# Graph network on one core: loops written out, and the first edge stage scatters complete sums plainly

## What was changed

`turns` and `weave` lose their hardware loops: every place is now written out in the program, in the same order of work, with constants in the place of registers. This holds for all stages and for all engines that use them.

In the first edge stage, the accumulating scatter becomes a plain one. Its index is a column of `sidx`, which holds the target node at the last slot of a run and an index out of bounds elsewhere; such rows are skipped. The copy of the index on ScalarE (`out_slot`) and its semaphore are gone. A run that goes over from one partition to the next must now be complete when it is written: each `res` is also stored to a new table `resd` in DRAM by the SP engine, `lead` is gathered from it at the end, and a second matmul with `LFn` adds its share before the last scatter.

```diff
 def turns(eng, count, ring, stages, step=None, per=0, start=0, tail=()):
-    ...
-    for i in range(first, first + peel):
-        for k in range(ring):
-            whole(i, k, True)
-    with eng.Fori(first + peel, count // ring) as i:
-        ...
-        for k in range(ring):
-            whole(i, k, False)
-    ...
+    places = max([count + lag for _, lag in stages] + [at + 1 for at, _ in tail])
+    for place in range(start, places):
         for f, lag in stages:
+            if start <= place - lag < count:
+                f(*divmod(place - lag, ring))
+        for at, f in tail:
+            if at == place:
+                f()

 def weave(eng, stages, step=None, tail=()):
-    with eng.Fori(start, end) as r:
-        ...
+    places = max([offset + stride * count for _, offset, stride, _, count, _ in stages] + [at + 1 for at, _ in tail])
+    for place in range(places):
         for f, offset, stride, first, count, _ in stages:
+            j, left = divmod(place - offset, stride)
+            if left == 0 and 0 <= j < count:
+                f(*divmod(first + j, RG))

-def scatter_add(pool, table, idx, src):
-    return pool.indirect_dma_start(table, bass.IndirectOffsetOnAxis(idx, 0), src, None, compute_op=ALU.add)
+def scatter(pool, table, idx, src):
+
+    return pool.indirect_dma_start(table, bass.IndirectOffsetOnAxis(idx, 0), src, None, bounds_check=NPAD - 1, oob_is_err=False)

+            @block.sync
+            def _(sp):
+                rows = K["resd"].rearrange("(p t) d -> t p d", t=T)
+
+                def keep(i, k):
+                    sp.wait_ge(s_res, upto(i, k))
+                    sp.dma_start(rows[RING * i + k], res[:, k, :]).then_inc(s_resst[k], 16)
+
+                turns(sp, T, RING, [(keep, 0)])

                 def put(i, k):
-                    pool.wait_ge(s_oslot, i * RING + (k + 1))
                     pool.wait_ge(s_res, upto(i, k))
-                    pool.sem_inc(s_go, 1)
-                    scatter_add(pool, target, out_slot[:, k, :], res[:, k, :]).then_inc(s_put[k], 16)
+                    scatter(pool, target, K["sidx"][:, RING * i + k:RING * i + k + 1], res[:, k, :]).then_inc(s_put[k], 16)

                 turns(pool, T, RING, [(fetch, 0), (put, RING)])
                 for k in range(RING):
+                    pool.wait_ge(s_resst[k], 16 * ITERS)
+                gather(pool, lead[:, :], K["resd"], K["lead_idx"][:, :]).then_inc(s_lead, 16)
+                for k in range(RING):
                     pool.wait_ge(s_put[k], 16 * (ITERS + 1))
                 pool.wait_ge(s_fin, 1)
-                scatter_add(pool, target, K["fin_idx"][:, :], fin[:, :]).then_inc(s_finput, 16)
+                scatter(pool, target, K["last_sidx"][:, :], fin[:, :]).then_inc(s_finput, 16)

# VectorE, result()
                     v.wait_ge(s_put[k], 16 * i + 16)
+                    if i:
+                        v.wait_ge(s_resst[k], 16 * i)

# TensorE
-                pe.matmul(psF[:, 0:D], K["LL"][:, :], res[:, RING - 1, :], start=True, stop=True).then_inc(s_finp, 1)
+                pe.wait_ge(s_lead, 16)
+                pe.matmul(psF[:, 0:D], K["LL"][:, :], res[:, RING - 1, :], start=True, stop=False)
+                pe.matmul(psF[:, 0:D], K["LFn"][:, :], lead[:, :], start=False, stop=True).then_inc(s_finp, 1)

# ScalarE, take()
-                    act.wait_ge(s_put[k], 16 * i + 16)
-                    act.copy(out_slot[:, k, :], K["scat_idx"][:, bass.ds(i * RING + k, 1)]).then_inc(s_oslot, 1)
```

More of the change, by code:

```diff
@@ L109, in build @@
         K["home_pre"] = [dram(f"home_pre{n}", (U + 1, P, 2 * w)) for n, w in enumerate(WIDE)]
+        K["resd"] = dram("resd", (P * T, D))
         K["loc"] = nc.dram_tensor("loc", (NPAD + (T + 1) * P, 1), I32).ap()
@@ L393, in turns @@
 def turns(eng, count, ring, stages, step=None, per=0, start=0, tail=()):
[L397 to L402, removed]
-        for f, lag in stages:
-            back, slot = divmod(k - lag, ring)
-            if not edge or start <= ring * (i + back) + slot < count:
-                f(i + back, slot)
-    for i in range(first, first + peel):
-        for k in range(ring):
-            whole(i, k, True)
-    with eng.Fori(first + peel, count // ring) as i:
-        if step:
-            step.loop(i - (first + peel), int(per * ring))
-        for k in range(ring):
-            whole(i, k, False)
[L416 to L424, removed]
+    places = max([count + lag for _, lag in stages] + [at + 1 for at, _ in tail])
+    for place in range(start, places):
+        for f, lag in stages:
+            if start <= place - lag < count:
[3 more added lines that the diff above has]
+                f()
 def prime(eng, *sems):
@@ L445, in tile_upto @@
     return PER * RG * i + (PER * b + t + 1 + PER * RG)
-BODY = 8
 def weave(eng, stages, step=None, tail=()):
-    def whole(r, q, edge):
+    places = max([offset + stride * count for _, offset, stride, _, count, _ in stages] + [at + 1 for at, _ in tail])
+    for place in range(places):
         for f, offset, stride, first, count, _ in stages:
[L457 to L469, removed]
-    with eng.Fori(start, end) as r:
[L471 to L482, removed]
+            j, left = divmod(place - offset, stride)
+            if left == 0 and 0 <= j < count:
+                f(*divmod(first + j, RG))
+        for at, f in tail:
+            if at == place:
+                f()
 def gather(pool, dst, table, idx):
@@ L516, in edges @@
         prime_tile = sb("prime", [P, RING, 4])
-        slot, out_slot = sb("slot", [P, RING, 2], I32), sb("oslot", [P, RING, 1], I32)
+        slot = sb("slot", [P, RING, 2], I32)
         xs = sb("xs", [P, RING, X + W])
@@ L520, in edges @@
         accT, res = sb("accT", [D, RING, P]), sb("res", [P, RING, D])
-        fin = sb("fin", [P, D])
+        fin, lead = sb("fin", [P, D]), sb("lead", [P, D])
         junk, logit, att = sb("junk", [P, RING, 2 * D]), sb("logit", [P, RING]), sb("attv", [P, RING])
@@ L527, in edges @@
         s_put = [K["dma_sem"](f"{tag}_put{k}") for k in range(RING)]
-        s_finput = K["dma_sem"](f"{tag}_finput")
+        s_finput, s_lead = K["dma_sem"](f"{tag}_finput"), K["dma_sem"](f"{tag}_lead")
+        s_resst = [sem(f"resst{k}") for k in range(RING)]
         s_slot = sem("slot")
-        s_oslot = sem("oslot")
         s_logit, s_att = sem("logit"), sem("att_s")
```

## What the kernel has to compute

```python
# layer 0
xs, xd = x[src], x[dst]
att = sigmoid(xs @ W_att[:d] + xd @ W_att[d:] + b_att)
messages = (xs @ W_msg + b_msg) * att
aggregated = segment_sum(messages, dst, num_segments=num_nodes)
gi = aggregated @ W_ih.T + b_ih          # a GRU cell over all nodes follows
...
x = layernorm(x + layer0(x))
x = layernorm(x + layer1(x))             # segment_sum(x[src]), linear, relu
x = layernorm(x + layer2(x))             # degree-normalised segment_sum, linear
x = layernorm(x + layer3(x))             # three GAT convolutions, 4, 4 and 6 heads
```

## Baseline

| | before |
|---|---|
| median of three runs | 6443.96 us |
| the profiled execution's own time | 6433.94 us |
| its span | 6431.9 us |
| PE busy | 4232.4 us (66%) |
| DVE busy | 3971.9 us (62%) |
| ACT busy | 3524.8 us (55%) |
| POOL busy | 4047.9 us (63%) |
| DMA: packets, moved | 789947, 1235.12 MB |
| instruction queues | q14 0.81 MB, q8 0.52 MB |

### Its profile

One profiled execution on the slowest core, in us unless ns is written; L12 is line 12 of the kernel. 1 busy time (PEld: TensorE's weight loads), 2 busy tenths in 40 slices (PEclk: granted clock), 3 DMA queues, 4 the chain that ended last, 5 costly groups with the idle time before them and its releaser, 6 DMA issues. The chain is left out here.

```text
span 6431.9 us, 114430 instructions
## 1 busy us (share of the span) xinstructions
PE 4232.4 (66%) x20838; PEld 3092.7 (48%) x20838; DVE 3971.9 (62%) x13563; ACT 3524.8 (55%) x9054; POOL 4047.9 (63%) x4449
## 2 busy tenths in 40 slices
PE   1222226999435666599988889977578880078785
PEld 0111113455224555477776678866467770044443
DVE  4444444666667888777763466655577771287776
ACT  0111113444786888788874445546656660078887
POOL 2777777775457666455546556657456656567776
PEclk8555557999556777799999999997699995599998
DMA  5222225744785666599997789976589991044443
GB/s 204 44 44 44 44 44 91 129 131 129 232 261 162 207 211 207 188 304 333 334 324 267 263 296 353 357 276 197 159 269 319 321 293 16 10 129 130 132 130 99
DMA packets 789947, 1235.12 MB, mean 192 GB/s; under 512 B 254262, under 2 KB 398078, under 8 KB 788152
## 3 DMA queue, kind: packets, MB, share of 16 engines
q1 hardware_dynamic: 641608, 1015.13, 47.3%
q0 software_dynamic: 148208, 218.65, 15.3%
HBM read 580.93 MB, written 656.29 MB: 192 GB/s over the span
## 5 line engine op out<-in xcount | busy, mean ns | idle before, releaser
L486 POOL DMA_INDIRECT g_got<-rows,srcb x588 | 584.3, 994 | 555.3 <-DVE g_diff L2165 417.0
L486 POOL DMA_INDIRECT g_seen<-sd,srcb x588 | 567.7, 966 | 249.2 <-issue 191.1
L486 POOL DMA_INDIRECT g_got<-rows,hidx x588 | 592.0, 1007 | 179.2 <-issue 178.9
L2336 PE MATMUL g_pY<-g3w,g_dT 128*128 128x512 f32 (+1 forms) x1568 | 554.4, 509 | 0.0
L486 POOL DMA_INDIRECT l_got<-x,edge_idx x393 | 372.9, 949 | 243.7 <-DVE l_bu L1398 140.5
L640 PE MATMUL e_psT<-ident,e_acc 128*128 128x128 f32 x196 | 92.9, 474 | 627.5 <-DVE e_acc L595 627.5
L665 ACT ACTIVATE e_attv<-e_logit,batt 128x1 f32<-128x1 f32 x196 | 57.7, 294 | 755.8 <-DVE e_logit L582 755.8
L486 POOL DMA_INDIRECT e_xs<-in_x,e_slot x392 | 379.8, 969 | 119.4 <-issue 112.1
L2336 PEld LDWEIGHTS g_pY<-g3w,g_dT 128*128 128x128 f32 x1568 | 304.7, 199 | 221.7 <-issue 204.0
L1550 PE MATMUL g_bank<-g2d,g_hx 128*128 128x264 f32 x1568 | 407.8, 390 | 0.0
L640 PEld LDWEIGHTS e_psT<-ident,e_acc 128*128 128x128 f32 x196 | 35.8, 183 | 743.0 <-DVE e_acc L595 389.7
(11 more groups left out here) (514 smaller groups left out, 14546.4 us busy)
## 6 DMA issues: line engine op xcount, KB each, us to landing
g_pre<-home_pre SPq DMA_DIRECT2D x198, 264.0 KB
rows<-g_h SPq DMA_DIRECT2D x198, 256.0 KB
rows<-l_hh SPq DMA_DIRECT2D x98, 512.0 KB, 4.9
turned<-l_hhT SPq DMA_DIRECT2D x98, 512.0 KB
g_hx<-turned SPq DMA_DIRECT2D x98, 512.0 KB
rows<-g_hh SPq DMA_DIRECT2D x98, 512.0 KB
turned<-g_hhT SPq DMA_DIRECT2D x98, 512.0 KB
accd<-g_acc SPq DMA_DIRECT2D x196, 256.0 KB
```

What stands on the lines that cost most here:

```text
L486: return pool.indirect_dma_start(dst, None, table, bass.IndirectOffsetOnAxis(idx, 0))
L2336: last = pe.matmul(to, dT[:, k % 2, kb, t * P:(t + 1) * P], rhs, start=(kb == 0), stop=(kb == KB - 1))
```

## Measured

Faster: a run takes 2.5% less time than it did.

The changed kernel takes 6277.68 us (median of four runs, 6273.94 to 6289.18) against 6443.34 us (median of four, 6438.09 to 6451.24): the ratio is 0.9745, with a 95% interval of 0.9728 to 0.9762, so 166 us less.

The account below looks back on a forecast made before the run. GpSimd was taken to set the first edge stage's pace, busy 700.67 of 883 us. The sum 6443.96 - 118 + 5 = 6331 us was taken as 6328 for small savings at the loops' edges, range 6250 to 6420 us.

Parts of the forecast that it names:

- the size from the last stage's scatter: First edge stage: each scatter falls from 1.622 to 1.019 us, as in the last stage; 196 slots save 118 us.
- about 5 us more at the end: End of the first edge stage: last store, a gather of 1.01 us and a matmul join the path; estimated 5 us.
- nothing else takes over: First edge stage: GpSimd's new pace of 3.86 us a slot stays far above VectorE's 1.84 us.
- GpSimd's gaps stay: Written-out scatters keep the loop's 0.30 us in front, so writing out the loops gains nothing on GpSimd.
- little elsewhere, as the waits that dominate are for data: Engines other than GpSimd: writing out the loops was expected to bring little, because data waits dominate.
- The term for the loops: Small savings at the loops' edges, for which the forecast was taken as 6328 instead of 6331 us.
- The feared price: Written-out code: rare long issue gaps, perhaps instruction fetches, could come often on dense engines and in stages with busy DMA queues.
- The strongest way to a slower kernel: Later stages: TensorE, VectorE and ScalarE wait for instructions, 150 to 200 gaps, ending at about 6500 us; slower 0.11.

## Looking back

### Why the prediction was right on the edge stage and too high on the total

- **The main cause.** GpSimd sets the pace of the first edge stage, and its indirect scatter takes 1.622 us when it accumulates and 1.018 us when it doesn't. That is 196 x 0.604 = 118 us, and the stage fell from 893.5 to 783.6 us, 110 us of the kernel's 166. With the accumulation alone put back into the changed kernel the stage took 905.9 us and the kernel 6383.56 us; with every row written plainly, none skipped, the scatter took 0.999 us and the stage 779.9 us. With the new scatter but the loops kept in all other stages, the kernel took 6320.97 us against 6435.65 us, 115 us less.
- **Right: the size from the last stage's scatter.** The prediction read 1.019 us from a plain scatter elsewhere in the same profile; the new one measured 1.018 us. It forecast 118 us less and about 5 us more at the end. From the last slot's scatter to the stage's end it was 13.4 us before (1002.9 to 1016.3) and 16.5 us after (889.0 to 905.5): 3 us more. What the forecast of this stage had not in it is that the 392 gathers grew from 0.969 to 0.980 us, 4 us in all: 118 less, 3 and 4 more come to about the 110 us that were measured, so the stage came close to the forecast of 113 us in part because the end was cheaper than forecast while the gathers were dearer.
- **Right: nothing else takes over.** VectorE is busy 379 of the stage's 783 us; the scatters waited 3.7 us for data; the added stores cost nothing that shows.
- **Right: written out, GpSimd's gaps stay.** With the loops written out alone, GpSimd's idle time in front of its edge-stage DMAs stayed at 0.30 us each. The stage still grew by 9 us, from 893.5 to 902.5 us, as its gathers took longer.
- **Wrong: that writing out the loops would bring "little elsewhere, as the waits that dominate are for data".** The term for the loops was 3 us and measured 51 us: with the loops alone written out the kernel took 6385.05 us against 6435.65 us. Most of it is layer 1, 795.8 to 755.4 us in that kernel. There VectorE mostly goes from one instruction straight to the next (624 us busy in 795 us), and in the loop it also ran 1450 register operations and branches, which the profile doesn't count as busy. With the loop put back on VectorE alone, layer 1 took 796.0 us; with loops on SyncE, TensorE and ScalarE but not on VectorE, 763.9 us. Some 13 of these 37 us lie at the 20 turns of the loop (0.87 us idle in place of 0.22 us before the same instruction), the rest at the addresses and waits in between. The row that tells it stood in the profile of before: VectorE's first accumulation of a place (one step of the loop's order) waited 25.5 us for "issue", in 70 places. It was passed over because it was small beside the waits of hundreds of microseconds, but those belong to engines that aren't the bottleneck of their stage.
- **The feared price didn't come.** The strongest way to a slower kernel was that engines wait for instructions in written-out code. The instruction queues moved 5.65 MB in place of 1.33 MB, and no later stage is slower by more than 4 us. GpSimd's `loc` scatters, whose gap of 7.4 us had given rise to the fear, show the same rare gap after (8.1 us). The Trainium skill, page "Runtime: NRT & Kernel Launch", section "Instruction fetch mechanics", says that an engine streams a long program by itself, block by block, and that crossing a block is mostly hidden. These stages agree with it. The same section calls a taken branch whose target is outside the engine's window a stall; when their loops went, the first GAT stage got 3.4 us shorter and the third 1.7 us longer, so their lengths show no such stall. What the trace does show is VectorE's pause at each turn of layer 1's loop, 0.74 us in the kernel before; whether it is such a stall isn't shown.
- **Small and open.** Other stages moved too, as a comparison of the two kernels that had loops in them with the six that had none shows: norm0 284.0 to 286.5 us with and 278.6 to 281.8 us without, layer 2 666.0 to 666.5 and 656.9 to 664.2 us, the first GAT 939.5 to 939.6 and 931.4 to 936.9 us, the second GAT 992.3 to 998.3 and 984.0 to 990.3 us, and the third GAT the other way, 1111.5 to 1112.4 and 1113.3 to 1115.0 us. On which engine these loops cost time wasn't tried.

### What to carry to other kernels

Price a hardware loop on the engine that sets the pace of a stage: if it goes from instruction to instruction, the register operations that the loop's counter needs (for an address or a wait) come onto the path, and so does each turn of the loop. Here, on VectorE, a turn cost 0.65 us and each of the other operations 17 ns as a mean, 36.6 us in all. Loops on the other three engines made the same stage 4.5 us longer, about as much as it varies by without them. Look at "issue" waits of the stage's busiest engine, even small ones, before long waits of idle engines. And where sums can be completed before they are stored, a plain indirect scatter costs GpSimd 0.6 us less for 128 rows than an accumulating one.

### What wasn't expected of the hardware

Writing out the loops made the edge stage 9 us longer (893.5 to 902.5 us), and its GpSimd gathers went from 969 to 990 ns, 8.2 us in all. The timeline of that run, with the loops written out alone, shows two gathers of the same kind:

```profile
501.69 0.32 DVE L565 TENSOR_SCALAR e_oh_hi<-e_iota,e_hi 128x392 f16<-128x392 f16 x1
501.80 1.03 POOL L441 DMA_INDIRECT e_xs<-in_x,e_slot  x1 [0.30 <-issue]
...
506.34 0.95 POOL L441 DMA_INDIRECT e_xs<-in_x,e_slot  x1 [0.30 <-issue]
506.35 0.32 DVE L565 TENSOR_SCALAR e_oh_hi<-e_iota,e_hi 128x392 f16<-128x392 f16 x1
```

The gather that starts while VectorE is inside the float16 `tensor_scalar` takes 1.03 us, the one that starts ahead of it 0.95 us. Over the stage of that run, 114 gathers start late in the pair of float16 instructions (`e_oh_lo`, then `e_oh_hi`; from 0.2 us after the start of the first to the end of the second) and take 1.027 us as a mean, the other 278 take 0.974 us. In the kernel before only one gather starts there. That makes 114 x 0.053 = 6 us of the 8. In the kernel after, the same VectorE instruction is held up as well: it begins 0.64 us into a gather and takes 0.49 us in place of 0.32 us, and the gather takes 1.05 us.

```profile
506.27 1.05 POOL L442 DMA_INDIRECT e_xs<-in_x,e_slot  x1 [0.30 <-issue]
...
506.91 0.49 DVE L580 TENSOR_SCALAR e_oh_hi<-e_iota,e_hi 128x392 f16<-128x392 f16 x1
```

In the kernel before it began only 0.14 us into the gather, and neither was held up:

```profile
500.19 0.95 POOL L486 DMA_INDIRECT e_xs<-in_x,e_slot  x1 [0.30 <-issue]
...
500.33 0.31 DVE L610 TENSOR_SCALAR e_oh_hi<-e_iota,e_hi 128x392 f16<-128x392 f16 x1
```

So the moment at which the two engines meet matters to both. The 187 `e_oh_hi` of the kernel before that start in the first 0.5 us of a running gather take 0.315 us; the 77 of the kernel after that start 0.5 to 0.7 us into one take 0.492 us, and their gathers 1.047 us; the mean of `e_oh_hi` over the stage went from 316 to 394 ns. The Trainium skill, page "SBUF — State Buffer", section "Who interferes with whom", names a port pair that VectorE, in its two-port modes, and GpSimd take as an exclusive lock for a whole instruction, whoever comes first. The traces agree with it only in part: the two engines do lengthen each other's instructions, but an early meeting costs nothing, and in a late one the gather that came first gets longer too, so over the whole instruction no such lock is seen here. That the port pair is the cause isn't shown either: no run took the VectorE instruction away.

It was also new that bounds and skipped rows cost a scatter next to nothing on GpSimd and save it nothing (1.018 against 0.999 us), although only the last slot of each run is written.
